# Reordering the start of an attention and ternary-FFN kernel, and moving half of w2's signs into attention

## What was changed

wq and wk come from the host laid out by head pairs, so that a pair's weights are one contiguous row of 1024 values in each partition. Twelve groups (head pair 0's Q and K, and pair 1's Q) are made in fours of tiles between the norm tiles, and V follows with no norm beside it. x has four buffers, which lie in the memory that will hold half of w2's signs. The sums of abs(w1) are shared out as three pieces to ScalarE, one to VectorE, during V. wv is loaded at norm tiles 6 and 9 instead of first; x loads no longer wait for it. The signs of w1 begin at attention step 4 (12 before), and after the mean of abs(w2) (step 102 instead of 122) 16 pieces of w2 are loaded again and signed within attention. The FFN makes the other 16, one sign operation after each VectorE convolution, in slices 0 and 1, whose convolutions are now split as in the other slices.

```diff
-    VLAG = 5
-    SA = 12
+    SA = 24
+    PRO = [q + ofs for q in range(4) for ofs in (0, 4, 8)]
+    w2a = sb(b2, "w2a", [128, 16 * D], F8, "right")
+    xinv = w2a.ap().bitcast(F32)
+    xin = [xinv[:, i * D:(i + 1) * D] for i in range(4)]
...
-    NW = 96
+    NW = 112
+        if k >= 96:
+            return dw2t[(k - 96) * 128:(k - 95) * 128, :]
...
-    MEAN1, MEAN2 = 12, 122
+    MEAN1, MEAN2 = 4, 102
...
-            for t in range(3, NT):
-                if t == 4:
-                    e.wait_ge(s_wv, 32)
+            for t in range(4, NT):
                 x_load(t)
...
-            for t in range(NT + VLAG):
-                if t < NT:
-                    x_transposes(t)
-                if t == VLAG:
-                    e.wait_ge(s_wv, 32)
-                if t >= VLAG:
-                    v_rows(t - VLAG)
-            e.wait_ge(s_ones, 1)
-            for G in range(LEAD // 2):
-                if G == 10:
+            e.wait_ge(s_ones, 1)
+            for t in range(NT):
+                x_transposes(t)
+                if t % 4 == 3:
+                    e.wait_ge(s_tev, 2 * t + 2)
+                    for G in PRO[3 * (t // 4):3 * (t // 4) + 3]:
+                        qk_half(G, 0)
+                        qk_half(G, 1)
+            e.wait_ge(s_wv, 32)
+            for t in range(NT):
+                if t == 14:
                     guard_sum(0)
-                qk_half(G, 0)
-                qk_half(G, 1)
+                v_rows(t)
...
-                    e.dma_start(out=dst[p % 2].ap().rearrange("p (i c) -> p i c", i=NC),
-                                in_=dw[name].rearrange("(i p) c -> p i c", p=128)[:, :, p * 128:(p + 1) * 128]
+                    e.dma_start(out=dst[p % 2][:, :], in_=dw[name][p * 128:(p + 1) * 128, :]
...
+                if t == 6:
+                    wv_load(0)
+                if t == 9:
+                    wv_load(1)
...
+            for t in range(NT):
+                if t < len(PRO):
+                    qk_max(PRO[t])
+                v_evac(t)
+                if t == 13:
+                    guard_col(0)
+                if t % 2 == 0:
+                    k = 2 * t + 3
+                    e.wait_ge(s_wld[3], 16 * (k // 4 + 1))
+                    e.reduce_sum(wsum[:, k:k + 1], wst[3][:, :], axis=AXX,
+                                 apply_absolute_value=True).then_inc(s_wdv, 1)
...
+            def w2_first():
+                for i in range(16):
+                    k = 96 + i
+                    e.wait_ge(s_wld[k % 4], 16 * (k // 4 + 1))
+                    if i >= 2:
+                        e.wait_ge(s_w2a, i - 1)
+                    e.tensor_scalar(out=t16[i % 2][:, :], in0=wst[k % 4][:, :], scalar1=swc[:, 1:2],
+                                    scalar2=None, op0=ALU.mult).then_inc(s_wdv, 1)
+                    yield
+                    e.wait_ge(s_wdv, k - SA + 1)
+                    e.tensor_scalar(out=w2a[:, i * D:(i + 1) * D], in0=t16[i % 2][:, :], scalar1=1.0,
+                                    scalar2=-1.0, op0=ALU.min, op1=ALU.max, saturate=False
+                                    ).then_inc(s_w2a, 1)
+                    yield
...
-                    next(work, None)
-            for _ in work:
+                    if u >= MEAN1:
+                        next(work, None)
+                    if u > MEAN2:
+                        next(work2, None)
+                        next(work2, None)
+            for _ in work2:
                 pass
...
-        return n < 2 * HCH or n % 2 == 0
+        return n % 2 == 0
...
-            for k in range(HCH):
+            for k in range(16):
...
-                if sm == 0 and i == 0:
-                    e.wait_ge(s_w2t, h + 1)
+                if sm == 0 and i == 0 and h >= 16:
+                    e.wait_ge(s_w2t, h - 15)
...
                 for k, n in enumerate(convs):
                     conv(n)
+                    if s < 2:
+                        next(signs, None)
...
-                if convs:
-                    absmax(s, 2)
-                else:
-                    for g in range(3):
-                        for _ in range(11):
-                            next(signs, None)
-                        absmax(s, g)
+                absmax(s, 2)
...
+    pairs = lambda a: np.ascontiguousarray(
+        a.reshape(NC, 128, H // 2, 128).transpose(2, 1, 0, 3).reshape(D, D))
+    wq, wk, wv, wo = pairs(f32(L0_attn_wq)), pairs(f32(L0_attn_wk)), f32(L0_attn_wv), f32(L0_attn_wo)
```

More of the change, by code:

```diff
@@ L95, in build_nc, with qk_pos @@
     NG = NP * 8
-    VLAG = 5
-    SA = 12
+    SA = 24
+    PRO = [q + ofs for q in range(4) for ofs in (0, 4, 8)]
+    def qk_pos(G):
+        return PRO.index(G) if G < len(PRO) else G
     b2 = contextlib.ExitStack()
+    w2a = sb(b2, "w2a", [128, 16 * D], F8, "right")
+    xinv = w2a.ap().bitcast(F32)
+    xin = [xinv[:, i * D:(i + 1) * D] for i in range(4)]
     B2all = sb(b2, "B2all", [128, NT * D], BF16, "right")
@@ L114, in build_nc @@
     bvB = sb(st1, "bvB", [128, D], F32)
-    xin = [sb(st1, f"xin_{i}", [128, D], F32) for i in range(3)]
     x1b = [sb(st1, f"x1b_{i}", [128, D], BF16) for i in range(2)]
@@ L138, in build_nc @@
         "s_idf", "s_bv", "s_small", "s_iden", "s_mask", "s_ones", "s_vones"))
-    s_xin = sems("s_xin", 3)
+    s_xin = sems("s_xin", 4)
     s_l1v, s_l1r, s_l1a, s_l1t, s_tev, s_wv, s_vmm, s_vev = (sem(n) for n in (
@@ L142, in build_nc @@
     s_wqk = sems("s_wqk", 2)
+    s_wq0, s_wk0, s_wq1, s_wk1 = sem("s_wq0"), sem("s_wk0"), sem("s_wq1"), sem("s_wk1")
     s_qk, s_qe, s_mv, s_gmm, s_gr, s_ng, s_ec = (sem(n) for n in (
@@ L146, in build_nc @@
     s_wo = sem("s_wo")
+    s_w2a = sem("s_w2a")
     s_wld = sems("s_wld", 4)
@@ L165, in piece_used @@
     def piece_used(e, k):
-        if k < SA:
-            e.wait_ge(s_wsA, k + 1)
+        if k >= 32:
+            e.wait_ge(s_wdv, k - SA + 1)
+        elif k % 4 == 3:
+            e.wait_ge(s_wdv, k // 4 + 1)
         else:
-            e.wait_ge(s_wdv, k - SA + 1)
+            e.wait_ge(s_wsA, k - k // 4 + 1)
     slots = []
-    MEAN1, MEAN2 = 12, 122
-    for G in range(LEAD // 2):
-        if G == 10:
-            slots.append(("guard", 0))
+    MEAN1, MEAN2 = 4, 102
+    for G in PRO:
         slots.append(("qk", G))
+    slots.append(("guard", 0))
     for u in range(NU):
@@ L188, in slot_free @@
         if r < 2:
-            e.wait_ge(s_vev, 29 + r)
+            return
+        if r in (13, 14):
+            e.wait_ge(s_vev, 43 - r)
             return
@@ L192, in slot_free @@
         if kind == "qk":
-            e.wait_ge(s_qe, i + 1)
+            e.wait_ge(s_qe, qk_pos(i) + 1)
         elif kind == "guard":
@@ L210, in x_load @@
             def x_load(t):
[L211 to L214, removed]
+                if t >= 4:
+                    e.wait_ge(s_l1a, t - 3)
+                e.dma_start(out=xin[t % 4][:, :], in_=dx[t * 128:(t + 1) * 128, :]
+                            ).then_inc(s_xin[t % 4], 16)
             def w_load(k):
@@ L224, in _ @@
             x_load(2)
-            e.dma_start(out=bvB[:, :], in_=dbv[0:1, :].partition_broadcast(128)).then_inc(s_bv, 16)
+            x_load(3)
             for dst, src in ((bqs, dbq), (bks, dbk), (cbs, dcb), (cws, dcw), (halves, dhalves)):
                 e.dma_start(out=dst[:], in_=src[:, :]).then_inc(s_small, 16)
-            for t in range(3, NT):
-                if t == 4:
-                    e.wait_ge(s_wv, 32)
+            for t in range(4, NT):
                 x_load(t)
-            for k in range(SA):
-                w_load(k)
-            for k in range(SA, 32 + 4):
+            e.dma_start(out=bvB[:, :], in_=dbv[0:1, :].partition_broadcast(128)).then_inc(s_bv, 16)
+            for k in range(32 + 4):
                 w_load(k)
@@ L242, in _ @@
                 w_load(k)
-                if k >= 40 and k % 2 == 0:
+                if k >= 40 and k % 2 == 0 and k < 104:
                     sign_store((k - 40) // 2)
-            for k in range(28, 32):
-                sign_store(k)
             for i in range(4):
@@ L266, in v_rows @@
                     g = 2 * t + ofs
-                    if g >= 4:
+                    if g < 2:
+                        e.wait_ge(s_qe, 11 + g)
+                    elif g == 28:
+                        e.wait_ge(s_gr, 1)
+                    elif g >= 4:
                         e.wait_ge(s_vev, g - 3)
@@ L279, in qk_half @@
                 if half == 0:
-                    if i == 0:
-                        e.wait_ge(s_wqk[p % 2], 32 * (p // 2 + 1))
+                    if G == 0:
+                        e.wait_ge(s_wq0, 16)
+                    elif G == 4:
+                        e.wait_ge(s_wk0, 16)
+                    elif G == 8:
+                        e.wait_ge(s_wq1, 16)
+                    elif G == 12:
+                        e.wait_ge(s_wk1, 16)
+                    elif i == 0:
+                        e.wait_ge(s_wqk[p % 2], 32 * (p // 2))
```

(109 more changed lines are left out.)

1 line of the change is left out of this document (removed).

## What the kernel has to compute

```python
x = x + layernorm(attn(layernorm(x)))     # 16 heads of 64, blocks of 128, band of +-128 keys
x = x + layernorm(ffn(layernorm(x)))
# attn: q, k, v = x@wq+bq, x@wk+bk, x@wv+bv; softmax over the 3 neighbouring blocks; out@wo+bo
def act_quant(x):                         # per row, 8 bit
    scale = 127.0 / clip(max(abs(x), -1), 1e-05)
    return clip(round(x * scale), -128, 127) / scale
def weight_quant(w):                      # ternary, one scale for the whole matrix
    scale = 1.0 / clip(mean(abs(w)), 1e-05)
    return clip(round(w * scale), -1, 1) / scale
# ffn: h = act_quant(x) @ weight_quant(w1).T   1024 -> 4096
#      h = silu(depthwise_conv1d(h, 3 taps) + b)
#      y = act_quant(h) @ weight_quant(w2).T   4096 -> 1024
```

## Where the time went without the edit

| | us |
|---|---|
| three runs | 1061.12, 1063.65, 1079.02 (median 1063.65) |
| the profiled execution, and its span | 1067.96, 1066.3 |
| first scores of attention, first transpose of the output projection | 153.7, 352.1 |
| first product of the FFN (start), second product of slice 0 (start) | about 522, 621.8 |
| PE, DVE, ACT, POOL busy | 917.1, 783.1, 543.6, 134.1 |
| DMA | 136.33 MB, 128 GB/s mean |
| one w2 piece's two sign operations on DVE | 0.75 + 0.69 |
| a convolution matmul of TensorE (three to a chunk) | 0.27 |

### Its profile

The page is one execution under the profiler, slowest core; times in us unless marked ns, Lnnn a source line. Parts: engine busy times, 40 slices in busy tenths (PEclk is TensorE's granted clock), DMA queues, the critical chain, the costliest instruction groups (busy, mean ns, idle before and its releaser), DMA issues.

```text
span 1066.3 us, 20783 instructions; the slowest of 8 cores (1047.1 to 1066.3 us)
## 1 busy us (share of the span) xinstructions
PE 917.1 (86%) x6324; PEld 550.7 (52%) x6324; DVE 783.1 (73%) x1357; ACT 543.6 (51%) x1107; POOL 134.1 (13%) x154
## 2 busy tenths in 40 slices
PE   0497959999999767774497999999999999999986
PEld 0243425555556323331375757758485775848532
DVE  2593568888886476776487959979797997979763
ACT  1216227877889355665474625729083562908300
POOL 2230100000000165655000000000000000000000
PEclk9998969999999889787698999999999999999988
DMA  9859599999972327455562620202021020102021
GB/s 187 156 146 268 105 252 255 247 254 267 253 250 81 134 74 220 157 167 161 205 226 80 218 60 21 81 16 70 15 80 21 22 80 18 63 1 80 2 79 40
DMA packets 74670, 136.33 MB, mean 128 GB/s; under 512 B 38338, under 2 KB 42690, under 8 KB 74564
## 3 DMA queue, kind: packets, MB, share of 16 engines
q1 hardware_dynamic: 55668, 126.52, 37.9%
q0 software_dynamic: 18896, 8.49, 7.0%
HBM read 118.31 MB, written 25.17 MB: 135 GB/s over the span
## 4 chain that ended last, share of the span: by engine, by line
PE 48%; DVE 1%; issue 1%; DVEq 0%; ACT 0%; POOLq 0%; POOL 0%; ACTq 0%
PE pA L1027 22%; PE pM L1064 20%; PE pC L1042 6%; PE pC L1053 0%; DVE apar L1242 0%; DVE Hi L1217 0%; DVE x2re L1187 0%; DVE x4b L1193 0%; DVE H2q L1211 0%; DVE st L1174 0%; PE pC L1048 0%; ACT Hs L1118 0%; PE pC L1049 0%; DVE sxB L1292 0%; DVEq L972 0%
## 5 line engine op out<-in xcount | busy, mean ns | idle before, releaser
L1027 PE MATMUL pA<-x3w,w1r 128*128 128x258 bf16 x2048 | 260.1, 277 | 4.2 <-POOL x3w L1141 4.2
L1064 PE MATMUL pM<-B2all,H2q 128*128 128x512 fp8e4 x1024 | 227.6, 382 | 5.2 <-DVE x4b L1193 5.1
L1027 PEld LDWEIGHTS pA<-x3w,w1r 128*128 128x128 fp8e4 x2048 | 200.3, 98 | 37.5 <-issue 4.4
L1064 PEld LDWEIGHTS pM<-B2all,H2q 128*128 128x128 bf16 x1024 | 100.6, 98 | 125.0 <-issue 9.7
L422 ACT ACTIVATE Ex<-pS,negC 128x384 bf16<-128x384 f32 (+1 forms) x256 | 129.1, 565 | 33.6 <-PE pS L320 33.3
L1105 ACT CAST Ab<-pA 128x258 bf16<-128x258 f32 x256 | 95.0, 374 | 92.9 <-PE pA L1027 82.7
L1242 DVE TENSOR_REDUCE apar<-Hs 128x256 f32<-128x2048 f32 x32 | 117.5, 3670 | 9.0 <-ACT Hs L1118 7.9
L1108 ACT ACTIVATE Hs<-pA,cws 128x256 f32<-128x256 f32 x96 | 46.1, 480 | 109.8 <-DVE Hi L1217 109.8
L1118 ACT ACTIVATE Hs<-pC,cbs,mwc 128x256 f32<-128x256 f32 x160 | 91.6, 573 | 15.5 <-DVE Hi L1217 9.2
L766 PE MATMUL po<-wvs,aT 128*128 128x512 bf16 x256 | 74.2, 442 | 11.9 <-ACT aT L783 11.7
L1042 PE MATMUL pC<-Ab,diag 128*128 128x256 bf16 x480 | 79.2, 273 | 0.9 <-DVE sxB L1292 0.7
(11 more groups left out here) (135 smaller groups left out, 1285.8 us busy)
## 6 DMA issues: line engine op xcount, KB each, us to landing
wst<-w1t SPq DMA_DIRECT2D x64, 512.0 KB, 6.5
wst<-w2t SPq DMA_DIRECT2D x32, 512.0 KB, 5.8
xin<-x SPq DMA_DIRECT2D x16, 512.0 KB, 4.9
xre<-x SPq DMA_DIRECT2D x16, 512.0 KB, 5.2
x2sp<-x2f SPq DMA_DIRECT2D x16, 512.0 KB, 5.7
x2re<-w2t SPq DMA_DIRECT2D x16, 512.0 KB, 5.0
x4b<-w2t SPq DMA_DIRECT2D x16, 512.0 KB, 5.1
x2re<-x2sp SPq DMA_DIRECT2D x16, 512.0 KB, 5.1
```

The lines of the kernel that those rows point to most:

```text
L1027: ins = e.matmul(pA[n % 3][:, 0:258], w1r[:, d * DH + h * 128:d * DH + (h + 1) * 128], x3w[s % 2][:, d * 260 + 1:d * 260 + 259], start=(d ...
L1064: ins = e.matmul(pM[i * 2 + ofs][:, :], H2q[sm % 2][:, h * TS + i * 128:h * TS + (i + 1) * 128], w2r[:, h * D + ofs * 512:h * D + (ofs + 1 ...
```

## A guess before measuring

It took TensorE to bound attention, with DMA as second limit. From 1063.65 us it took 14 us for attention's earlier end and 5 us for the FFN, output projection unchanged: about 1045 us, range 1028 to 1059 us.

## Measured

Slower: a run takes 1.3% more time than it did.

The changed kernel takes 1076.82 us (median) against 1062.54 us before; the ratio is 1.013 (95% interval 1.0101 to 1.0158). The profiled execution took 1074.79 us, its slowest core 1073.2 us.

| us | before | changed | difference |
|---|---|---|---|
| start to first scores | 148.4 | 137.7 | -10.7 |
| first scores to last Q, K product (104 steps) | 171.3 | 177.9 | +6.6 |
| last Q, K product to first transpose of the output projection (24 steps) | 26.1 | 40.9 | +14.8 |
| output projection, to the first FFN product | 167.0 | 165.4 | -1.6 |
| first FFN product to slice 0's second product | 98.4 | 92.3 | -6.1 |

What follows compares the result with a forecast made beforehand.

Steps and rivals of the forecast that it cites:

- the start: Start to first scores: loading and norm about 60 us, V 58 to 62 us, first scores near 124 us, 30 us earlier.
- the FFN: Slices 0 and 1: half of the convolutions leave TensorE for VectorE, 5 us gained from both slices.
- Only V stands behind the last tile: Start: Q, K groups go between the norm tiles and wv lands meanwhile, so V alone remains, 58 to 62 us.
- Attention's length: Attention: 31 us of w2 loading added to DMA work, 22 us of gaps, end near 338 us, about 14 us earlier.
- the pricing by total DMA work: Attention: DMA busy some 285 of the first 352 us, plus 8.4 MB of w2 at 268 GB/s, 31 us.
- attention won't keep all of the start's gain: Attention: DMA is its second limit, so of 30 us at the start about 14 us remain at its end.
- The strongest way to the other side: Attention: w1, wo, w2 streams starve VectorE, normalisation holds TensorE back, end unmoved, about 1060 us; no separate chance given.

## Looking back

### Why the prediction was wrong

It forecast 1045 us (1028 to 1059), faster; the kernel became 1.3% slower. **The main cause is the signing of 16 pieces of w2 on VectorE in attention's last steps.** Without these pieces the rest of the change was 0.5% faster than the kernel before (ratio 0.995, interval 0.9924 to 0.9976), with them it is 1.3% slower; the stretch from the last Q, K product to the output projection took 26.1 us before, 40.9 us with them, 25.4 us without them, 25.4 us when they were loaded but not signed, and 40.5 us when the operations were made without any load. (The kernel without them isn't a rival version: those signs have to be made somewhere.)

The terms of the sum, in means over the cores: the start gained 10.7 us instead of 30, attention grew by 21.3 us instead of 16, and the FFN gained 1.6 us instead of 5. So the signing made the kernel slower, but the term of the sum that was furthest off is the start. The kernel without the signing, at 1056.39 us, would have been inside the range.

- **The start: 10.7 us earlier instead of 30.** "Only V stands behind the last tile" is the step that failed here. The Q, K groups of the last four tiles stand there too (8.1 us, 65.9 to 74.0 us on the slowest core), and V began at 71.9 us (mean of the cores) instead of 60. V then took 64.2 us; I had allowed 58 to 62. VectorE waited for a w1 piece before every second tile and so held up V's evacuation (its way out of PSUM): with all sums on ScalarE, V took 56.2 us. The forecast also started from the slowest core's 153.7 us (the mean was 148.4), but on the slowest core the gain was no larger (153.7 to 142.8 us).
- **Attention's length: near in size, by luck, and from the wrong engine.** I lengthened attention by 16 us, by DMA work: 8.4 MB more at 268 GB/s, 31 us. It grew by 21.3 us (197.4 to 218.7), 14.8 of them in the last 24 steps. The step that failed here is the pricing by total DMA work, with VectorE's signs put at nothing: the last 24 steps had DMA to spare, and the same loads without the signs ran there at 317 to 326 GB/s at no cost. What was short was VectorE's time between two normalisations. Each frees a PSUM buffer for every second step, and four sign operations (0.74 + 0.69 + 0.75 + 0.69 us) between them made a pair of steps 3.55 us, where ScalarE's exponentials alone set 0.94 us a step, 1.9 a pair, in the kernel without the pieces. The VectorE load was seen, but only the DMA sum was carried into the forecast.
- **The clock made it a little worse.** While TensorE waited for these normalisations (1.45 to 2.95 us at a time between 330 and 342 us) its granted clock went from 1.00 to 0.50, and it stayed at 0.50 through 340 to 360 us, also for the steps after the last sign operation at 355 us, which took 1.31 us each instead of 0.94. While VectorE signed, nearly without a gap, it set the pace, so an estimate of the clock's cost is the four steps behind that, 4 x (1.31 - 0.94) = 1.5 us. This was not in the sum at all. The Trainium skill, TensorE: Matmul & The Clock Gate, section HAM oscillation — how this bites in real kernels, describes waits (there for a DMA) that let the clock drop so that the next work starts at half rate; the trace agrees (0.50), with waits for VectorE in their place.
- **Earlier is not kept.** With all sums on ScalarE the first scores came 7.2 us earlier than in the changed kernel, attention ended only 3.3 us earlier and the program took 1.0066 of the time before. This part of the argument (attention won't keep all of the start's gain) was right. The 104 steps up to the last Q, K product took 6.6 us more than before; on the kernel without w2 pieces, where they took 5.1 us more, loading wo behind them gave back 3.6 us. So wo among the w1 and w2 streams is most of that. The way it costs: in these steps VectorE waited 8.2 us for loads instead of 3.0 before, so the guard (a bound on a head pair's scores that VectorE works out) came late, and TensorE waited 4.7 us for it instead of 0.3. With wo late 1.9 us of such waits are left, about the size of the 1.5 us that remain; what causes these is open.
- **The FFN: 1.6 us instead of 5** (533.6 to 532.0). The mechanism was right: the second product of slice 0 starts 6.1 us earlier after the first FFN product, and slice 1's column maximum then ends late and holds up the second half of slice 0's second product. I only took too much off. Slice 0 gains nothing up to its maximum, because VectorE now ends that stretch: TensorE waits 12.43 us for its maximum where it waited 4.14 us before, and gets it 51.2 us after the first FFN product instead of 50.2 (means). TensorE's waits for the two maxima, of slices 0 and 1, before and then changed:

```profile
573.00 0.45 PE L1048 MATMUL pC<-sb_idenf,amx 128*128 128x128 f32 x1 [4.14 <-DVE amx L1270]
...
635.48 0.27 PE L1048 MATMUL pC<-sb_idenf,amx 128*128 128x128 f32 x1
```

```profile
582.70 0.45 PE L1105 MATMUL pC<-sb_idenf,amx 128*128 128x128 f32 x1 [12.43 <-DVE amx L1324]
...
641.60 0.30 PE L1105 MATMUL pC<-sb_idenf,amx 128*128 128x128 f32 x1 [3.80 <-DVE amx L1324]
```

- The strongest way to the other side (w1, wo and w2 streams starving VectorE all through attention, about 1060 us) named the right engine and half of the reason. Up to the last Q, K product it was starved (6.6 us more for the steps, 4.4 of them in TensorE's waits for the guard and none for the normalisation); the larger loss, 14.8 us, came where it was overloaded. The output projection changed by 1.6 us, as good as not.

### What to carry to other kernels

Before work is moved into a stage, find the instruction in it that frees a buffer for the busiest engine, and add the moved work to the time between two of those: a stretch in which an engine is half idle can still have no room on the path. A total (DMA bytes over bandwidth) bounds a stage but doesn't place the loss; price the tail and the steady part of a stage separately. When a phase is reordered so that "only X is left behind", list what the last piece of input still has to go through, at the clock that the engine has there.

### What was not expected of the hardware

- With the w2 pieces loaded but not signed, the slowest core moved 317 to 326 GB/s from 320 to 340 us, at a DMA share of 0.81 to 0.96, and core 0 372 GB/s from 310 to 320 us, while in mid-attention 268 GB/s (kernel before) and 281 GB/s (kernel without the pieces) went with a share of 1.03.
- wq and wk laid out contiguously cut GpSimd's queue from 18896 to 4560 packets for the same 8.49 MB, but its time only from 7.0% to 5.7% of 16 engines' span. The Trainium skill, DMA: Bandwidth & Descriptors, section Specifications, gives 512 B as the least transfer for line rate; packets under 512 B fell from 38338 to 21954 here, with that modest effect on the queue's time.
- TensorE's clock stayed at 0.50 for some 20 us in which TensorE was busy 7.3 to 8.5 of every 10 us (340 to 360 us), after a stretch at 5.2 of 10.
